# Four score groups in a row and one sum for two steps' products, in the last step of a split-precision attention

### What is the reference?

```python
x = hidden_states * rsqrt(mean(hidden_states ** 2) + EPS) * ln_weight
h_q, h_k, h_v = heads(x @ w_q.T), heads(ctx @ w_k.T), heads(ctx @ w_v.T)      # H, DH = 32, 128
score = einsum('bqhd,bkhd->bhqk', h_q, h_k) + position_bias[None]
score = softmax(where(m, score, -inf)); score = where(m, score, 0.0)
attn = einsum('bhqk,bkhd->bqhd', score, h_v).reshape(b, lq, H * DH)
out = hidden_states + attn @ w_out.T                                        # then gated into x
```

### Which lines change?

Buffers for groups 2 and 3 of the last step's scores (`s_last`) and for groups 0 and 1 of its attended values (`at_last`) are laid over the place of the query weights. In the last step all four score groups are made before the first turn, and VectorE and ScalarE take their parts in a new order. Products 4 to 7 of the step before go to banks 0, 1, 6 and 7 with `stop=False`, one before each of the next turns or scores, and the last step's products 4 to 7 are summed onto them in the same banks (`start=False`); VectorE adds these four banks once, where it added twice. Products 0 to 3 use banks 2 and 3.

```diff
@@ -157,6 +157,11 @@
             if m == "v":
                 ctx_w = ExitStack()
                 x_raw = sb(ctx_w, "x_raw", [P, NB, D])
+                ctx_w.close()
+            if m == "q":
+                ctx_w = ExitStack()
+                s_last = sb(ctx_w, "s_last", [P, 2, 4, P])
+                at_last = [sb(ctx_w, f"at_last{l}", [P, 2, HT], F32R) for l in range(2)]
                 ctx_w.close()
             low = sb(ctx_a, f"w_{m}1", [P, w_cols[m]], F32R)
             w_part[m] = [sb(ctx_a, f"w_{m}0", [P, w_cols[m]], F32R), low]
@@ -185,6 +190,9 @@
         wk_, wv_, wo_, wo_final = by_chunk("k"), by_chunk("v"), by_head("o"), by_head("k")
         wq_ = [w[:].rearrange("p (s c n) -> p s c n", s=7, c=2) for w in w_part["q"]]
         wq_block = w_raw["q"][:].rearrange("p (s n) -> p s n", s=7)
+
+        s_at = lambda p, g: (s_last if is_step(p, NHP - 1) and g >= 2 else sA)[:, g % 2]
+        at_at = lambda l, p, g: (at_last if is_step(p, NHP - 1) and g < 2 else atT)[l][:, g % 2, :]
         q_at = lambda h, half: qT[:, h, half * HT:(half + 1) * HT]
         rv = sb(ctx_a, "rv", [P, NB])
         xvar = sb(ctx_a, "xvar", [P, 2, NB])
@@ -789,7 +797,7 @@
             def exps(p, g):
                 act.wait_ge(S("m_ready"), 4 * p + g + 1)
                 for t in range(4):
-                    e = act.activation(sA[:, g % 2, t, :], sA[:, g % 2, t, :], ACT.Exp, bias=nmA[:, g % 2, t:t + 1],
+                    e = act.activation(s_at(p, g)[:, t, :], s_at(p, g)[:, t, :], ACT.Exp, bias=nmA[:, g % 2, t:t + 1],
                                        scale=-1.0, accum_out=smA[:, g % 2, t:t + 1])
                 e.then_inc(S("e_done"), 1)
 
@@ -799,7 +807,7 @@
 
             def store_at(p, g):
                 act.wait_ge(S("pv"), 4 * p + g + 1)
-                act.activation(atT[0][:, g % 2, :], bank(5), ACT.Copy).then_inc(S("at_hi"), 1)
+                act.activation(at_at(0, p, g), bank(5), ACT.Copy).then_inc(S("at_hi"), 1)
 
             def head_pair(s):
                 p, par, turn, units, _ = s
@@ -809,37 +817,43 @@
                     return bank((n + 1 + par) % 2)
 
                 def keys(n):
-                    if not last:
-                        store_keys(n % 2, n // 2, unit_bank(n), units + n + 1)
+                    store_keys(n % 2, n // 2, unit_bank(n), units + n + 1)
 
                 exps(p, 0)
                 exps(p, 1)
+                if last:
+                    store_pT(p, 0)
+                    exps(p, 2)
+                    store_at(p, 0)
+                    store_pT(p, 1)
+                    exps(p, 3)
+                    store_at(p, 1)
+                    store_pT(p, 2)
+                    store_at(p, 2)
+                    store_pT(p, 3)
+                    store_at(p, 3)
+                    return
                 keys(0)
                 store_pT(p, 0)
                 store_at(p, 0)
-                if not last:
-                    round_q(p + 1)
+                round_q(p + 1)
                 keys(1)
                 store_pT(p, 1)
-                if last:
-                    store_at(p, 1)
                 exps(p, 2)
                 keys(2)
-                if not last:
-                    store_at(p, 1)
+                store_at(p, 1)
                 exps(p, 3)
                 keys(3)
-                if not last:
-                    store_half(q_at(0, 1), unit_bank(K_UNITS), units + K_UNITS + 1)
-                    round_w("o", p)
-                    round_w("k", p + 2)
+                store_half(q_at(0, 1), unit_bank(K_UNITS), units + K_UNITS + 1)
+                round_w("o", p)
+                round_w("k", p + 2)
                 if par == 0 and not is_step(p, NHP - 2):
                     round_w("v", turn)
                 store_pT(p, 2)
                 store_at(p, 2)
                 store_pT(p, 3)
                 store_at(p, 3)
-                if par == 1 and not last:
+                if par == 1:
                     for n in range(V_UNITS):
                         store_v(n, unit_bank(STEP_UNITS + n), units + STEP_UNITS + n + 1)
             steps(act, head_pair)
@@ -1167,7 +1181,7 @@
                     pe.wait_ge(S("x_split"), NPAIR + m)
                 queries_of(0, m, K_UNITS + V_UNITS - 1, bank(m % 2))
 
-            def out_product(p, b, dst):
+            def out_product(p, b, dst, start=True, stop=True):
                 w = wo_final if is_step(p, NHP - 1) else wo_
                 if b == 0:
                     pe.wait_ge(S("at_lo"), 4 * p + 3)
@@ -1180,7 +1194,8 @@
                 n, t = 0, slice(b % 4 * P, (b % 4 + 1) * P)
                 for h in range(2):
                     for l, r in PASSES:
-                        mm = pe.matmul(dst, atT[l][:, h, t], w[r][:, h, :], start=n == 0, stop=n == 5)
+                        mm = pe.matmul(dst, at_at(l, p, b // 4 * 2 + h)[:, t], w[r][:, h, :], start=start and n == 0,
+                                       stop=stop and n == 5)
                         n += 1
                 mm.then_inc(S("o_done"), 1)
 
@@ -1226,7 +1241,7 @@
                 def turn_probs(g):
                     pe.wait_ge(S("p_ready"), 4 * p + g + 1)
                     for t in range(4):
-                        mm = pe.transpose(bank(4)[:, t * P:(t + 1) * P], sA[:, g % 2, t, :], ident[:])
+                        mm = pe.transpose(bank(4)[:, t * P:(t + 1) * P], s_at(p, g)[:, t, :], ident[:])
                     mm.then_inc(S("tp"), 1)
 
                 def attend(g):
@@ -1248,29 +1263,38 @@
                 scores(0)
                 scores(1)
                 if last:
-                    out(p - 1, 4)
-                    out(p - 1, 5)
-                    pe.wait_ge(S("q_out"), Q_UNITS * p + 7)
-                    out_product(p - 1, 6, bank(0))
-                    out_product(p - 1, 7, bank(1))
+
+                    def begin(b, dst):
+                        if dst == 0:
+                            pe.wait_ge(S("q_out"), Q_UNITS * p + 7)
+                        if dst > 1:
+                            pe.wait_ge(S("o_added"), NB * p + dst - 9)
+                        out_product(p - 1, b, bank(dst), stop=False)
+
+                    begin(4, 0)
+                    pe.wait_ge(S("s_added"), 4 * p + 1)
+                    scores(2)
+                    begin(5, 1)
+                    pe.wait_ge(S("s_added"), 4 * p + 2)
+                    scores(3)
                     turn_probs(0)
-                    scores(2)
+                    begin(6, 6)
                     attend(0)
                     turn_probs(1)
-                    scores(3)
+                    begin(7, 7)
                     attend(1)
-                    for b, dst in enumerate((6, 7, 0, 1)):
-                        if b == 2:
-                            turn_probs(2)
-                        pe.wait_ge(S("o_added"), NB * p + b - 1)
-                        out_product(p, b, bank(dst))
+                    turn_probs(2)
+                    pe.wait_ge(S("s_added"), 4 * p + 4)
+                    out_product(p, 0, bank(2))
                     attend(2)
                     turn_probs(3)
+                    out_product(p, 1, bank(3))
                     attend(3)
-                    for b, dst in enumerate((6, 7, 4, 5)):
-                        if b < 2:
-                            pe.wait_ge(S("res"), b + 1)
-                        out_product(p, 4 + b, bank(dst))
+                    for b in (2, 3):
+                        pe.wait_ge(S("res"), b - 1)
+                        out_product(p, b, bank(b))
+                    for b, dst in enumerate((0, 1, 6, 7)):
+                        out_product(p, 4 + b, bank(dst), start=False)
                     return
                 if not first:
                     out(p - 1, 4)
@@ -1871,12 +1895,12 @@
                     if g == 0:
                         dve.wait_ge(S(f"pb{par}_ld"), 16 * turn)
                     dve.wait_ge(S("s_done"), 4 * p + g + 1)
-                    dve.tensor_tensor(sA[:, h], bank(2 + h).rearrange("p (t k) -> p t k", t=4),
+                    dve.tensor_tensor(s_at(p, g), bank(2 + h).rearrange("p (t k) -> p t k", t=4),
                                       pbias[:, par, h, :].unsqueeze(1).to_broadcast([P, 4, P]), ALU.add)\
                        .then_inc(S("s_added"), 1)
                     dve.drain()
                     for t in range(4):
-                        e = dve.tensor_tensor_reduce(out=sA[:, h, t, :], in0=sA[:, h, t, :], in1=madd[:, 4 * half + t, :],
+                        e = dve.tensor_tensor_reduce(out=s_at(p, g)[:, t, :], in0=s_at(p, g)[:, t, :], in1=madd[:, 4 * half + t, :],
                                                      scale=-1.0, scalar=0.1 * BIG, op0=ALU.add, op1=ALU.min,
                                                      accum_out=nmA[:, h, t:t + 1])
                     e.then_inc(S("m_ready"), 1)
@@ -1888,12 +1912,12 @@
```

(31 more changed lines are left out.)

### What did one profiled run look like?

One profiled execution on the slowest core, in us unless ns is written; L12 is line 12 of the kernel. 1 busy time (PEld: TensorE's weight loads), 2 busy tenths in 40 slices (PEclk: granted clock), 3 DMA queues, 4 the chain that ended last, 5 costly groups with the idle time before them and its releaser, 6 DMA issues.

```text
span 1617.3 us, 25912 instructions
## 1 busy us (share of the span) xinstructions
PE 1572.8 (97%) x8958; PEld 1264.1 (78%) x8958; DVE 981.2 (61%) x2633; ACT 742.1 (46%) x2151; POOL 399.3 (25%) x278
## 2 busy tenths in 40 slices
PE   8999999999999999999989999999999999899997
PEld 7888888888888888888875877868696788666556
DVE  6762663626636356363676774848576767756677
ACT  5442443424434244343433462735355332288873
POOL 3131320313203132032204300000001343376651
PEclk9999999999999999999999999999999999999999
DMA  5111111101111011110224000000001613000001
GB/s 179 54 43 34 59 45 41 42 29 55 42 52 42 29 55 42 52 43 30 79 79 195 14 1 14 0 13 0 0 1 41 223 52 107 14 14 14 1 1 53
DMA packets 34436, 76.22 MB, mean 47 GB/s; under 512 B 5569, under 2 KB 18497, under 8 KB 32193
## 3 DMA queue, kind: packets, MB, share of 16 engines
q1 hardware_dynamic: 34368, 75.36, 14.1%
HBM read 73.25 MB, written 2.10 MB: 47 GB/s over the span
## 4 chain that ended last, share of the span: by engine, by line
PE 78%; DVE 10%; ACT 5%; issue 3%; DVEq 2%; POOL 1%; DMA 1%; POOLq 0%; SPq 0%; ACTq 0%
PE banks L1183 11%; PE banks L1128 10%; PE banks L1101 9%; PE banks L1109 9%; PE banks L1333 9%; PE banks L1437 5%; PE banks L1239 4%; PE banks L1222 3%; PE banks L1409 3%; ACT p L978 2%; PE banks L1229 2%; PE banks L1540 2%; PE banks L1563 1%; PE banks L1357 1%; PE banks L1547 1%
## 5 line engine op out<-in xcount | busy, mean ns | idle before, releaser
L1183 PE MATMUL banks<-w_o,atT 128*128 128x512 f32 x720 | 180.2, 396 | 0.0
L527 POOL TENSOR_TENSOR w_q<-w_raw_q,w_q 128x1792 fp32r<-128x1792 f32 x15 | 61.1, 4070 | 479.6 <-ACT w_q L733 479.6
L1101 PE MATMUL banks<-cT,w_k 128*128 128x512 f32 x720 | 178.0, 396 | 0.0
L1128 PE MATMUL banks<-w_v,cT 128*128 128x512 f32 x768 | 176.6, 390 | 0.0
L1128 PEld LDWEIGHTS banks<-w_v,cT 128*128 128x128 f32 x768 | 143.9, 188 | 29.9
L1109 PE MATMUL banks<-xT,w_q 128*128 128x512 f32 x672 | 163.8, 394 | 0.7 <-ACT kT L723 0.7
L1874 DVE TENSOR_TENSOR sA<-banks,pbias 128x512 f32<-128x512 f32 x64 | 44.1, 690 | 186.5 <-PE banks L1222 185.8
L1183 PEld LDWEIGHTS banks<-w_o,atT 128*128 128x128 f32 x720 | 131.9, 188 | 25.7
L1101 PEld LDWEIGHTS banks<-cT,w_k 128*128 128x128 f32 x720 | 131.9, 188 | 25.6
L1109 PEld LDWEIGHTS banks<-xT,w_q 128*128 128x128 f32 x672 | 123.7, 188 | 26.1 <-ACT kT L723 1.1
L792 ACT ACTIVATE sA<-sA,nmA 128x128 f32<-128x128 f32 x256 | 99.5, 393 | 56.9 <-DVE nmA L1879 56.6
(11 more groups left out here) (280 smaller groups left out, 3273.7 us busy)
## 6 DMA issues: line engine op xcount, KB each, us to landing
w_raw_v<-in_w0v SPq DMA_DIRECT2D x8, 1024.0 KB, 4.8
w_raw_q<-in_w0q SPq DMA_DIRECT2D x16, 512.0 KB, 3.3
w_raw_k<-in_w0k SPq DMA_DIRECT2D x15, 512.0 KB, 3.5
w_raw_o<-in_w0o SPq DMA_DIRECT2D x15, 512.0 KB, 3.3
cTp<-in_ctxT SPq DMA_DIRECT2D x12, 512.0 KB, 4.0
wq_raw<-in_wq SPq DMA_DIRECT2D x1, 3072.0 KB, 10.4
wo<-in_wo SPq DMA_DIRECT2D x1, 3072.0 KB, 20.1
x_res<-in_x SPq DMA_DIRECT2D x4, 512.0 KB, 11.3
```

Source lines behind the costliest of these rows:

```text
L527: pool.tensor_tensor(w_part[slot][1][:], w_raw[slot][:], w_part[slot][0][:].bitcast(F32), ALU.subtract).then_inc(S(f"w{slot}_lo"), 1)
L1101: mm = pe.matmul(dst, wk_[l][:, c, h * P:(h + 1) * P], cT[r][:, c, half * HT:(half + 1) * HT], start=c == 0 and n == 0, stop=c == DC - 1 a ...
L1128: mm = pe.matmul(dst, cT[l][:, c, b * P:(b + 1) * P], wv_[r][:, c, :], start=n == 0, stop=n == 3 * DC - 1)
L1183: mm = pe.matmul(dst, atT[l][:, h, t], w[r][:, h, :], start=n == 0, stop=n == 5)
```

### How long did it take before?

| | |
|---|---|
| median of 3 runs | 1620.5 us (1618.6 to 1621.03) |
| profiled execution | 1619.05 us, span 1617.3 us, granted clock 0.996 |
| TensorE busy | 1572.8 us, 97% of the span |
| VectorE, ScalarE, GpSimd busy | 981.2, 742.1, 399.3 us |
| last step, first scores done to first turned rows of the feed-forward | 818.00 to 848.79 us |

### What happened to the run time?

Change in run time: -0.32%.

The changed kernel took 1614.25 us (median of 9 runs, 1612.15 to 1615.67) where the kernel before took 1619.61 us (9 runs, 1617.29 to 1621.03): a ratio of 0.9968, with a 95% interval of 0.9958 to 0.9979, or 3.4 to 6.8 us less. The profiled executions are 1619.05 and 1614.25 us, 4.80 us apart.

A forecast was written before the change was run, and what follows sets the result against it. TensorE was taken to bound the first attention's last step, losing 5.9 us to waits and slow clock; less 1.5 and 0.2 us of remaining waits, 4.2 us go, giving 1616.3 us, range 1614.5 to 1618.5 us.

The forecast's parts named there:

- What bounds the stretch: Last step of the first attention: TensorE sets the pace; its waits and slow clock there come to 5.9 us.
- The waits that remain: Last step: three short waits before attended group 1, turn 2, first output product, about 1.5 us; layer norm perhaps 0.2.
- Early scores: Last step: score groups 2 and 3, held by places of groups 0 and 1 (1.76 us wait), are scored at once.
- Products spread between the turns: Last step: the previous step's eight half products are spread between turns instead of standing in a 5.74 us block.
- The four additions of VectorE: Last step: four VectorE additions, some 0.7 us each, go away, but VectorE isn't what ends this stretch.
- The clock: Last step: twelve matmuls' slow clock, 1.58 us, goes, since no gap is longer than 1 us.
- The later stages: Behind the last step: loads are released with the stage, and later stages, bound by TensorE, keep the gain.

### Why was the prediction right in direction and wrong in size?

The prediction was 1616.3 us, 4.2 us less than the first three runs of the kernel before, in a range of 1614.5 to 1618.5 us. Measured were 1614.25 us, 5.36 us less than 1619.61 us: faster, as forecast, and just below the range.

**The main cause.** TensorE's matmuls are the same ones; it waits less for VectorE and ScalarE while it does them. Between the last step's first output product and the first turn (transposition) of normalised rows, called the stretch here, it waited 4.50 us before and 1.22 us after. In the profiled executions a fall of its clock, 1.58 us, is gone too; 3.28 + 1.58 = 4.86 us against 4.81 us measured for the stretch, which took 30.79 us before and 25.98 us after. All of it lies behind the first output product that uses the step's own attended groups. That product comes no earlier (12.41 us into the stretch, 12.42 before), as the turn of group 2 now fills part of the wait ahead of it. Behind it, products 1 to 3 of the step now stand between and behind the attended groups 2 and 3, while ScalarE and VectorE store those groups, where all four had stood ahead of them.

Two runs show that neither the new order of these products nor the rest of the change gives this alone. With only the old order put back, the stretch took 30.24 us for 25.98: 2.3 us of waits and 1.76 us of slow clock came back, and the kernel took 1617.57 us, 2.0 us less than before. With only the new order put into the kernel before, the waits went ahead to the turns of groups 2 and 3, whose probabilities were not ready (1.26 + 0.69 + 0.28 us), and the time, 1618.73 us, could not be told from before (from 2.4 us less to 0.6 more). That the waits are the change's doing is shown by these two; that the clock's 1.58 us are, is not (see the clock below).

**What bounds the stretch.** Right. The prediction had TensorE set the pace there and summed 5.9 us of its waits and slow clock; with a wait of 0.17 us that it left out, it is 6.08 us.

**The waits that remain.** This is the step that failed, a term of the sum that was mis-sized: three waits of about 1.5 us together, ahead of attended group 1, turn 2 and the first own product, and 0.2 us ahead of the layer norm's rows. Measured were 0.32, nothing and 0.74 us, and 0.16 us at the end; turn 2 was not held up at all. The stretch gave 4.81 us where 4.2 were forecast, 0.61 more: 0.48 from these waits, 0.17 from the one left out, less 0.04 that the sum does not place. The forecast also started from 1620.5 us, the median of three runs, where nine gave 1619.61. Of the 2.05 us between forecast and measurement, 0.89 are this start, 0.61 the stretch, and 0.55 can't be placed; the interval of the gain, 3.4 to 6.8 us, is wider than that. A range of 4 us was narrow for a kernel whose nine runs before the change spread over 3.7 us.

**Early scores.** Half right. The prediction put the first wait, 1.76 us, down to score groups 2 and 3 having to wait for the places of groups 0 and 1, and replaced it by shorter ones. Scoring them early did matter: with those shared places again and the rest of the change kept, the stretch took 28.37 us and the kernel 1616.46. But the event behind that wait, the first own product, still waits for the remainder of group 1 (what the rounding leaves of its result, stored by VectorE) and comes at the same time. What early scores buy is that turn 2 fits ahead of that product: it came 12.41 us into the stretch with them, and 14.80 us with the shared places.

**Products spread between the turns.** Right, as a part: with all four products of the step before ahead of turn 0, the stretch took 1.65 us more (27.63 us, 1615.98 in all).

**The four additions of VectorE.** The prediction said that VectorE is not what ends the stretch, and gave the four saved additions no weight. That holds where they can stand in idle time: undone, with the additions behind the normalising of group 3 and behind remainder 3, the stretch took 26.00 us. With the additions early it took 27.86 us, as three of them, 2.06 us, held up turn 2 by 2.03 us. So the sum in one bank is worth nothing or 1.9 us, by where the alternative puts its additions.

**The clock.** The outcome came as forecast, and may be luck. The prediction let the clock stay up because no wait would be longer than 1 us; the longest left is 0.74 us, and the granted clock was 1.00 throughout the stretch. But longer waits passed without a fall too: 2.03 us with the additions early, and 1.75 us in the kernel before with the new product order alone, where the work up to that wait was that of the kernel before. So the runs do not show that the change removes the fall in every execution, nor how much of the 5.36 us it is in the timed runs; 1.58 of the 4.2 us forecast hung on it.

**The later stages.** Right, as far as one profile of each shows: from the end of the stretch to the end of the span the changed kernel took 767.8 us, the kernel before 768.5, so the gain was kept.

### What carries over to other kernels?

When one engine's short steps feed a chain of stores, look for independent work of the busy engine that can stand between two links, and make the inputs of the next link early enough that it fits there. Here the order and the rest of the change took 4.8 us off the stretch together; in the timed runs, everything but the order was worth 2.0 us, and the order alone nothing that could be measured. Before counting saved instructions as a gain, see whether they could stand in idle time: four additions cost 0 or 1.9 us by their place. Read a gain window by window, cut at the same event in both kernels: the event behind the wait that looks like the target (1.76 us here) may come no earlier, and the gain arise behind it. And before counting a fall of the clock as part of a gain, profile the same kernel, and a kernel with the same work up to there, more than once.

### What was not expected of the hardware?

The fall of TensorE's clock did not follow one wait. In the kernel before, in two profiled executions, twelve matmuls behind waits of 1.76 and 1.75 us took 4.58 and 4.59 us; in the kernel with the same work up to that point and another order behind it, they took 2.97 us behind a wait of 1.75 us. With the old product order in the changed kernel, the fall came 10.6 us behind the first own product, after waits of 1.07 and 1.41 us, and cost 1.76 us.

The same shows where the kernels do not differ. Near 41 us each has the same short matmuls, sixteen records, behind a wait of 2.13 to 2.17 us. TensorE's timeline of the changed kernel:

```profile
41.25 2.02 PE L1170 MATMUL banks<-diag,x_res 128*128 128x128 f32 x16 [2.15 <-DVE stage_a L1815]
```

and of that with the old product order:

```profile
41.06 3.59 PE L1170 MATMUL banks<-diag,x_res 128*128 128x128 f32 x16 [2.15 <-DVE stage_a L1815]
```

Of the nine profiled executions used here, they took 2.02 us in four and 2.74 to 3.63 us in five. So a fall that is there in one execution and not in another need not come from a change of the program.

The Trainium skill, TensorE: Matmul & The Clock Gate, section "What's actually happening", says that the lower clock is the default state and that activity lifts it; the rows agree so far that each of these falls came behind waits of TensorE, and that the clock rose again while it worked on without one: in the kernel before, the next twelve matmuls of the same size took 3.00 us. What decides whether such a stretch brings a fall stays open: these runs show stretches of the same kind with a fall and without.
